# Router and slot ranks once for two images in the first ten of sixteen, with six row buffers

### What does this kernel compute?

```python
x = x + conv_attention(group_norm(x))            # rank-16 linear attention
t = tokens(x)                                    # 16 x 256 tokens, 128 wide
t = t + attention(layer_norm(t))                 # 8 heads of 16, softmax over 256 keys
xf = layer_norm(t)
probs = softmax(xf @ router_w + router_b)        # 8 experts
topk_p, topk_i = top_k(probs, 2)
gates = zeros.at[token, topk_i].set(topk_p)
h = xf @ w1[e] + b1[e]                           # for every expert e
gated = silu(h @ wg[e] + bg[e]) * (h @ wv[e] + bv[e])
y = gated @ w2[e] + b2[e]
t = t + sum_e(gates[:, e] * y)
```

### What does the change do?

For images 0 to 9 the logits of two images go to one tile of four token columns, and the router (softmax sum, two maxima, one-hot rows, mask, running count), the ranks and the slots are computed once for both. From image 10 on every image is a group by itself. The router of a pair starts in an odd step behind the last row sums and goes on into the first half of the next step; new places for `next(route)` are put there. The pair's ranks come at step first+9, so an image is scattered nine steps behind its convolution up to image 7; steps 17 and 18 scatter two images each (8 and 9, 10 and 11), and the rest seven steps behind as before. The row buffers are a ring of six. The logits' maximum `lneg` is taken per image, outside the router. The product of one-hot row and slot is one operation for both choices. Three semaphores of the split of the maxima become one.

```diff
-ROUTE = 22
+PAIRED = 10
+ROUTED = (*((b, 2) for b in range(0, PAIRED, 2)), *((b, 1) for b in range(PAIRED, B)))
+CHOSEN = 15
+SENT = 3
...
+def routed(g):
+    return sum(CHOSEN + TPB * n for _, n in ROUTED[:g])
+def chosen(g):
+    return routed(g) + CHOSEN + TPB * ROUTED[g][1]
+def group_of(b):
+    return next((g, b - first) for g, (first, n) in enumerate(ROUTED) if first <= b < first + n)
+def ranked_at(t):
+    return [g for g, (first, n) in enumerate(ROUTED) if t == first + n + 5 + n]
+def sent_at(t):
+    if t <= PAIRED + 6:
+        return [t - 9] if t >= 9 else []
+    b = {PAIRED + 7: PAIRED - 2, PAIRED + 8: PAIRED}.get(t)
+    return [b, b + 1] if b is not None else [t - 7]
...
-            def scatter_rows(b, q, n):
-
-                done_after(pool, met, (s["route"], b + 1, ROUTE), (s["copy_ok"], b + 1),
-                           (s["tag_ok"], b + 1), (s["gate_ok"], b + 1))
+            def scatter_rows(b, n):
+
+                g, i = group_of(b)
+                done_after(pool, met, (s["copy_ok"], b + 1), (s["tag_ok"], b + 1))
+                pool.wait_ge(s["send"], SENT * (g + 1))
+                pool.wait_ge(s["gate_ok"], g + 1)
                 for k in range(TPB):
                     pool.indirect_dma_start(
-                        out=slots, out_offset=bass.IndirectOffsetOnAxis(ap=dest[q][:, n, k:k + 1], axis=0),
-                        in_=rows[q][:, n, k, :], in_offset=None).then_inc(s[f"row_st{q}"], 16)
+                        out=slots, out_offset=bass.IndirectOffsetOnAxis(
+                            ap=dest[g % 2][:, n, TPB * i + k:TPB * i + k + 1], axis=0),
+                        in_=rows[b % ROW_RING][:, n, k, :], in_offset=None
+                        ).then_inc(s[f"row_st{b % ROW_RING}"], 16)
...
-                if live(t - 7):
-                    scatter_rows(t - 7, o, 0)
+                sent = sent_at(t)
+                for b in sent:
+                    scatter_rows(b, 0)
                 if live(t - 1):
                     lo_parts(t - 1, o)
-                if live(t - 7):
-                    scatter_rows(t - 7, o, 1)
+                for b in sent[:1]:
+                    scatter_rows(b, 1)
                 b, q = t - 3, o
...
                     root(b, q, nm2, ve2, rs2, nb2, "nm2_ok", "ve2_ok", "rs2_ok", "nb2_ok", "tn2_ok")
+                for b in sent[1:]:
+                    scatter_rows(b, 1)
...
-                    rows_sent(act, b - 2, q)
-                    done(act, s["gate_ok"], b - 1)
-                    layer_norm(b, q, rs2, nb2, rows2[q], "nb2_ok", "tn2_ok", "t3_mm")
+                    rows_sent(act, b - ROW_RING)
+                    layer_norm(b, q, rs2, nb2, rows2[b % ROW_RING], "nb2_ok", "tn2_ok", "t3_mm")
...
-                    done(act, s["route"], b, ROUTE, 1)
-                    for k in range(TPB):
-                        act.activation(lexp[q][:, k, :], lg[q][:, k, :], ACT.Exp,
-                                       bias=lneg[q][:, k, :]).then_inc(s["lexp_ok"], 1)
+                    done(act, s["lneg_ok"], b + 1)
+                    g, i = group_of(b)
+                    for k in range(TPB * i, TPB * i + TPB):
+                        act.activation(lexp[g % 2][:, k, :], lg[g % 2][:, k, :], ACT.Exp,
+                                       bias=lneg[g % 2][:, k, :]).then_inc(s["lexp_ok"], 1)
...
-            def router(b, q):
-                n = [0]
+            def logits(b):
+                g, i = group_of(b)
+                v = slice(TPB * i, TPB * i + TPB)
+                done(dve, s["rt_mm"], b + 1)
+                dve.tensor_tensor(lg[g % 2][:, v], W[1][:, 0:TPB * E].rearrange("p (k e) -> p k e", k=TPB),
+                                  along(rb_b, TPB), ALU.add).then_inc(s["lg_ok"], 1)
+                done(dve, s["lg_ok"], b + 1)
+                dve.tensor_reduce(lneg[g % 2][:, v], lg[g % 2][:, v], AX.X, ALU.max,
+                                  negate=True).then_inc(s["lneg_ok"], 1)
+            def router(g):
+                first, images = ROUTED[g]
+                q, nt, n = g % 2, TPB * images, [routed(g)]
+                logs, sums, inv = lexp[q][:, 0:nt], lsum[q][:, 0:nt], linv[q][:, 0:nt]
+                probs, top, hits = prb[q][:, :, 0:nt], gates[q][:, :, 0:nt], hit[q][:, :, 0:nt]
+                wish, first_of, one = pickd[q][:, :, 0:nt], best[q][:, :, 0:nt], onehot[q][:, :, 0:nt]
                 def did(ins):
                     n[0] += 1
                     ins.then_inc(s["route"], 1)
                 def wait():
-                    done(dve, s["route"], b, ROUTE, n[0])
-                did(dve.tensor_reduce(lneg[q][:], lg[q][:], AX.X, ALU.max, negate=True))
-                yield
-                done(dve, s["lexp_ok"], b + 1, TPB)
-                did(dve.tensor_reduce(lsum[q][:], lexp[q][:], AX.X, ALU.add))
+                    dve.wait_ge(s["route"], n[0])
+                done(dve, s["lexp_ok"], first + images, TPB)
+                did(dve.tensor_reduce(sums, logs, AX.X, ALU.add))
                 yield
                 wait()
-                did(dve.reciprocal(linv[q][:], lsum[q][:]))
+                did(dve.reciprocal(inv, sums))
                 yield
                 wait()
-                did(dve.tensor_tensor(prb[q][:, 0], lexp[q][:], over(linv[q][:], E), ALU.mult))
+                did(dve.tensor_tensor(probs[:, 0], logs, over(inv, E), ALU.mult))
                 for c in range(2):
                     yield
                     wait()
                     if c == 1:
-                        did(dve.scalar_tensor_tensor(prb[q][:, 1], onehot[q][:, 0], -2.0, prb[q][:, 0],
+                        did(dve.scalar_tensor_tensor(probs[:, 1], one[:, 0], -2.0, probs[:, 0],
                                                      ALU.mult, ALU.add))
                         yield
                     wait()
-                    did(dve.tensor_reduce(gates[q][:, c], prb[q][:, c], AX.X, ALU.max))
+                    did(dve.tensor_reduce(top[:, c], probs[:, c], AX.X, ALU.max))
                     yield
                     wait()
-                    did(dve.tensor_tensor(hit[q][:, c], prb[q][:, c], over(gates[q][:, c], E), ALU.is_equal))
+                    did(dve.tensor_tensor(hits[:, c], probs[:, c], over(top[:, c], E), ALU.is_equal))
                     yield
                     wait()
-                    did(dve.tensor_tensor(pickd[q][:, c], hit[q][:, c], along(prefer, TPB), ALU.mult))
+                    did(dve.tensor_tensor(wish[:, c], hits[:, c], along(prefer, nt), ALU.mult))
                     yield
                     wait()
-                    did(dve.tensor_reduce(best[q][:, c], pickd[q][:, c], AX.X, ALU.max))
+                    did(dve.tensor_reduce(first_of[:, c], wish[:, c], AX.X, ALU.max))
                     yield
                     wait()
-                    did(dve.tensor_tensor(onehot[q][:, c], pickd[q][:, c], over(best[q][:, c], E), ALU.is_equal))
+                    did(dve.tensor_tensor(one[:, c], wish[:, c], over(first_of[:, c], E), ALU.is_equal))
                 yield
                 wait()
-                did(dve.tensor_tensor(mask[q][:], onehot[q][:, 0], onehot[q][:, 1], ALU.add))
-                did(dve.tensor_tensor(cum[q][:, 0], cum[1 - q][:, 1], mask[1 - q][:, 1], ALU.add))
+                did(dve.tensor_tensor(mask[q][:, 0:nt], one[:, 0], one[:, 1], ALU.add))
+                last = TPB * ROUTED[g - 1][1] - 1 if g else PT - 1
+                did(dve.tensor_tensor(cum[q][:, 0], cum[1 - q][:, last], mask[1 - q][:, last], ALU.add))
+                for k in range(1, nt):
+                    yield
+                    wait()
+                    did(dve.tensor_tensor(cum[q][:, k], cum[q][:, k - 1], mask[q][:, k - 1], ALU.add))
+                assert n[0] == chosen(g)
+                done(dve, s["copy_ok"], first + images)
+                r = first % ROW_RING
+                dve.tensor_copy(row_ring[:, r:r + images, :, :, C].rearrange("p i c k -> p c i k"),
+                                top.rearrange("p c (i k) o -> p c i (k o)", i=images)).then_inc(s["gate_ok"], 1)
                 yield
-                wait()
-                did(dve.tensor_tensor(cum[q][:, 1], cum[q][:, 0], mask[q][:, 0], ALU.add))
-                done(dve, s["copy_ok"], b + 1)
-                dve.tensor_copy(rows[q][:, :, :, C], gates[q][:].rearrange("p c k o -> p c (k o)")
-                                ).then_inc(s["gate_ok"], 1)
-                assert n[0] == ROUTE - 4
-                yield
-            def send_to_slots(b, q):
-                done(dve, s["rank_mm"], b + 1)
-                dve.tensor_tensor(slot[q][:], W[2][:, 0:TPB * E].rearrange("p (k e) -> p k e", k=TPB),
-                                  along(first_slot, TPB), ALU.add).then_inc(s["route"], 1)
-                done(dve, s["route"], b, ROUTE, ROUTE - 3)
-                for c in range(2):
```

(123 more changed lines are left out.)

11 lines of the change are left out of this document (5 added, 6 removed).

### What does the profiler show before the change?

How to read it: one execution, slowest core, us unless ns; L and a number is a source line. 1 busy time by engine, 2 the same in 40 slices (tenths; PEclk the granted TensorE clock), 3 DMA queues, 4 the chain that set the end, 5 groups by cost and what they waited for, 6 DMA issues and landing times.

```text
span 442.8 us, 9475 instructions
## 1 busy us (share of the span) xinstructions
PE 366.6 (83%) x2624; PEld 258.8 (58%) x2624; DVE 288.2 (65%) x1075; ACT 262.3 (59%) x662; POOL 213.6 (48%) x316
## 2 busy tenths in 40 slices
PE   3786898999999999988787876688889889888675
PEld 1453565565656555555443452487777768777575
DVE  3358597999999999999995564055444454454213
ACT  2364578898898889987655321254455444554303
POOL 1133134467666666776555443045655555565600
PEclk9999899999999999999987698699999999999989
DMA  8545566256763363447300014422232223211178
GB/s 269 120 101 148 154 190 166 64 168 180 193 196 109 117 166 102 123 134 193 98 26 27 20 33 120 113 69 74 78 91 74 79 74 90 64 49 40 47 273 302
DMA packets 43481, 52.38 MB, mean 118 GB/s; under 512 B 8339, under 2 KB 36019, under 8 KB 43283
## 3 DMA queue, kind: packets, MB, share of 16 engines
q1 hardware_dynamic: 38470, 41.08, 33.5%
q0 software_dynamic: 4544, 9.38, 6.4%
q10 hardware_dynamic: 416, 1.33, 1.1%
HBM read 33.80 MB, written 19.76 MB: 121 GB/s over the span
## 4 chain that ended last, share of the span: by engine, by line
PE 35%; DVE 19%; ACT 14%; issue 14%; DMA 7%; POOL 4%; another core or an unknown queue 2%; DVEq 1%; SPq 1%; ACTq 1%; POOLq 0%
DVE gT_both L1208 4%; DVE mneg L987 4%; ACT rest L829 3%; PE MX L1253 3%; PE W L1579 3%; DMA prob<-res 2%; ACT prob L623 2%; PE EX L1569 2%; PE MX L1353 2%; PE PV L1569 2%; DVE yb L1216 2%; PE W L1302 2%; PE PV L1275 2%; ACT tn L644 2%
## 5 line engine op out<-in xcount | busy, mean ns | idle before, releaser
L987 DVE TENSOR_REDUCE mneg<-MX 128x2 f32<-128x512 f32 x128 | 83.8, 676 | 5.6 <-PE MX L1253 5.1
L623 ACT ACTIVATE prob<-EX 128x512 f32<-128x512 f32 x128 | 70.9, 598 | 11.4 <-PE EX L1263 10.3
L534 POOL DMA_INDIRECT slots<-rows,dest x64 | 63.2, 988 | 22.2 <-issue 16.4
L1579 PE MATMUL W<-w2s,gT_both 128*128 x312 | 43.9, 284 | 15.4 <-DVE yb L1216 10.0
L1263 PE MATMUL EX<-qst,kst 99*128 99x256 bf16 x256 | 48.3, 285 | 8.0 <-ACT prob L623 5.8
L1253 PE MATMUL MX<-kst,qst 96*128 96x256 bf16 x256 | 49.7, 277 | 6.0 <-DVE mneg L987 4.6
L1579 PEld LDWEIGHTS W<-w2s,gT_both 128*128 128x128 f32 x312 | 38.3, 191 | 26.3 <-issue 25.5
L609 POOL DMA_INDIRECT res<-ys,xt_more x36 | 34.8, 967 | 25.7 <-issue 13.5
L1569 PE MATMUL EX<-xT,Ae_both 128*128 128x256 f32 x156 | 41.0, 386 | 0.0
L1275 PE MATMUL PV<-prob,vaug 128*32 128x256 f32 x512 | 36.0, 401 | 3.3 <-ACT prob L623 2.4
L1200 DVE COPY Ae_both<-A 128x512 f32 x39 | 16.6, 427 | 33.3 <-PE PV L1569 15.7
(11 more groups left out here) (214 smaller groups left out, 812.1 us busy)
## 6 DMA issues: line engine op xcount, KB each, us to landing
qk_parts<-parts SPq DMA_DIRECT2D x16, 384.0 KB
qst<-qk_parts SPq DMA_DIRECT2D x16, 192.0 KB
kst<-qk_parts SPq DMA_DIRECT2D x16, 192.0 KB
xt_more<-slots SPq DMA_DIRECT2D x18, 130.0 KB, 2.1
qst<-qk_parts SPq DMA_DIRECT2D x16, 128.0 KB
kst<-qk_parts SPq DMA_DIRECT2D x16, 128.0 KB
X<-res SPq DMA_DIRECT2D x4, 512.0 KB, 7.4
prob<-res SPq DMA_DIRECT2D x4, 512.0 KB, 8.7
```

Source lines behind the costliest of these rows:

```text
L534: pool.indirect_dma_start(out=slots, out_offset=bass.IndirectOffsetOnAxis(ap=dest[q][:, n, k:k + 1], axis=0), in_=rows[q][:, n, k, :], in_ ...
L623: act.activation(prob[:, h, :, :], EX[h % 2][:], ACT.Exp, scale=SCALE).then_inc(s["ex_ok"], 1)
L987: dve.tensor_reduce(mneg[p][:, 2 * pair:2 * pair + 2, k], MX[c % 2][:], AX.X, ALU.max, negate=True).then_inc(s["mx_ok"], 1)
L1579: mm = pe.matmul(y_b[q][:, u, :], gT[q][:, k, u * P:(u + 1) * P], w2s[:, bass.ds(e, 1), k, :].rearrange("p o c -> p (o c)"), start=(k == 0 ...
```

### How fast was the old version?

| | before |
|---|---|
| median of runs | 441.74 us |
| the profiled execution, its own time | 444.62 us |
| its span | 442.8 us |
| granted TensorE clock, mean | 0.961 |
| PE busy | 366.6 us (83%), 2624 instructions |
| VectorE (DVE) busy | 288.2 us (65%), 1075 instructions |
| ScalarE (ACT) busy | 262.3 us (59%), 662 instructions |
| GpSimd (POOL) busy | 213.6 us (48%), 316 instructions |

### What happened to the run time?

| | before | with the change |
|---|---|---|
| median of ten runs each | 443.91 us | 450.16 us |
| the profiled execution, its own time | 444.62 us | 450.73 us |
| its span | 442.8 us | 448.9 us |
| granted TensorE clock, mean | 0.961 | 0.942 |
| VectorE busy | 288.2 us, 1075 instructions | 280.2 us, 964 instructions |

What follows compares the result with a forecast made beforehand. VectorE was taken as nearly full, with TensorE and ScalarE close behind; 5 us gained over ten steps, less 1 to 1.5 us for steps 17 and 18, gave net 3.5 us: 438.2 us, range 434.0 to 441.9.

Steps and rivals of the forecast that it cites:

- the price of the two late steps: Steps 17 and 18: two rankings topping step 17 and eight GpSimd scatters of about 1 us each cost 1 to 1.5 us.
- VectorE's relief: Image loop: a pair takes 27 small VectorE operations instead of 48, saving 1.7 us per image, about 17 us over ten.
- The gain per step: Ten paired steps: even steps' statistics come 1.4 us earlier, gaining 0.5 us per image on average, 5 us in all.
- The reason that the prediction gave: Behind the layer-norm statistics: ScalarE is full with exps, xn and xs, so statistics 1.4 us earlier find it not free.
- removing VectorE work could not shorten a step by much: Image loop, 140 to 190 us: TensorE and ScalarE are also busy, so at most about 1 us per image.
- the way to the other side: ScalarE and TensorE absorb the ten steps' gain; double steps delay onrm and maxima's parts by 3 us: 444.5 us; slower 0.10.
- waits on the row buffers: Scatters: six row buffers take away waits that cost almost nothing before.

### Why was the prediction wrong?

**The main cause.** The kernel became slower by 1.5% because the scatters of two images, eight instead of four, fall into step 17 and again into step 18. Both steps together took 30.8 us instead of 22.6, against a gain of 1.6 us in the ten steps with paired routers. A kernel with the doubles moved to steps 19 and 20 shows what they cost: compared with the one that differs from it in this alone, steps 17 and 18 fell by 5.6 us and steps 19 and 20 rose by 5.7 us, and the kernel stayed slow (ratio 1.0101). And with routers for single images and only the scatters postponed and doubled, the two steps took 28.3 us, again 5.7 us above the kernel before, and the kernel was slower too (ratio 1.0137, interval 1.0075 to 1.0200).

**The step that failed** is the price of the two late steps. The prediction put the second ranking at the top of step 17 and the eight additional scatters of about 1 us each on GpSimd together at 1 to 1.5 us; they took 8.2 us. The direction of this term was right and its size was not. The eight scatters alone hold GpSimd for 1.27 us each from start to start, 10.2 us in all. The prediction gives no working for its price; it is what would be left if most of them filled idle time. GpSimd has idle time there, but behind its chores: it is one queue, and the scatters stand ahead of the split of the row maxima, the root of the second norm and the next onrm (PV divided by its row sums), each of which TensorE, ScalarE or VectorE wait for. GpSimd's busy share, 57 to 64% between 190 and 260 us of the changed kernel, does not show that.

**How the 8.2 us divide**, as far as shown, each part as the difference of two traces:

- 5.6 us are the doubled scatters, by the kernel with the doubles moved away. Of these, some 4.1 us belong to the scatters themselves, beyond the time that they hold GpSimd: with small GpSimd operations of about the same total in the place of the second image's scatters, steps 17 and 18 took 12.97 and 12.95 us, and with the scatters 15.06 and 15.00 (with four `dest` buffers, which hold the slot numbers that the scatters read, in place of two). The small operations cost the other 1.4 us: without either, the steps took 12.93 and 11.56 us, so all of it lies in step 18. That is GpSimd's lateness, as far as one run with the small operations can tell.
- 1.9 us stayed in step 17 (12.93 us against 10.99) when the doubles were moved away. The kernel with single images had 1.8 us less in the two steps than the one with pairs, so this part goes with the pairs; the second ranking at the top of step 17 accounts for 0.66 us from one `dest` to the next, and TensorE's clock was lower there (below).
- 0.7 us went from the two steps with four dest buffers in place of two (the wait at the top of step 18 was 1.33 us), but the whole time did not fall (450.52 against 450.16 us).

In the traces the 4.1 us go with completions of TensorE that arrive late. The PV group's (the sixteen matmuls that weight the values with the exps) arrives 1.3 to 1.6 us behind the end of the last of six scatters, in each of the nine steps of five kernels that had both such a run and a PV group issued during it, and ScalarE's last two exps wait for it, 2.5 us in step 17 of the changed kernel. Counted from oT they start at 10.8 to 10.9 us in both steps with scatters and four dest buffers, at 10.0 us with the small operations, and at 8.5 us in an undisturbed step 18; so 0.8 to 0.9 of the 2.1 us per step stand there. A second one is the ranking's matmul, which VectorE waits for at the top of the next step: behind step 17 of the kernel with four dest buffers its completion came 1.16 us late, and with the small operations 0.01 us. What holds them back was not found.

**The clock.** Steps 17 and 18 together, first of the kernel before, then of the changed kernel, then of the one with the doubles moved away:

```profile
core 0: us, PE busy (x) PEld busy (x) DVE busy (x) ACT busy (x) POOL busy (x), PEclk, DMA share, GB/s
212.60:235.19 22.59, 17.55 (x151) 9.70 (x149) 19.84 (x85) 13.72 (x34) 12.54 (x22) 0.92 0.24 61
210.68:241.46 30.78, 20.70 (x149) 11.28 (x148) 20.07 (x83) 13.84 (x34) 20.19 (x30) 0.80 0.22 60
208.43:232.92 24.49, 19.88 (x149) 11.14 (x148) 19.98 (x82) 13.71 (x34) 12.54 (x22) 0.79 0.21 56
```

The last two had the same mean granted share, 0.80 and 0.79, and differ by 6.3 us, so the clock is not what makes the doubled steps long. But both are below the 0.92 of the kernel before, and TensorE's busy time is 2.3 us above it even without the doubles: this may be most of the 1.9 us above. In the changed kernel the clock first fell to its lower level, 1.2 GHz, at 212.4 us, ahead of the first additional scatter (215.22 us), and in the kernel before only at 227.4. What brought it down earlier is not shown. The changed kernel's stretches from 190 us on:

```profile
core 0: us, PE busy (x) PEld busy (x) DVE busy (x) ACT busy (x) POOL busy (x), PEclk, DMA share, GB/s
190.00:215.00 25.00, 19.98 (x173) 12.17 (x172) 22.64 (x95) 18.05 (x46) 15.30 (x26) 0.95 0.56 148
215.00:235.00 20.00, 14.30 (x108) 7.79 (x107) 13.46 (x53) 9.23 (x22) 12.85 (x18) 0.81 0.12 39
235.00:260.00 25.00, 19.69 (x118) 10.25 (x114) 11.09 (x63) 10.41 (x27) 14.21 (x22) 0.59 0.09 28
```

Between 205 and 270 us TensorE was granted the lower level for 17 us before and for 31 us after; in the stretch 235 to 260 us the mean granted share fell from 0.73 to 0.59. No run holds the clock and takes the scatters away, so its part of the whole time is open.

**VectorE's relief was oversized.** "1.7 us per image, about 17 us" came from counting 21 operations of a pair at their mean duration of 0.17 us. The trace shows 0.67 us per image less busy time between 140 and 190 us: durations of neighbours overlap, for instance `lsum` from 168.08 for 0.16 us and the next row maximum from 168.15 us in the kernel before, so a small operation behind another costs less than its printed duration.

**The gain per step was oversized.** 0.5 us were counted, 0.16 came. The reason that the prediction gave, that other engines are full right behind, fits the trace: nb, mrow and tn stand as close as before. But it was not ScalarE alone: with its 0.6 us operation xs left out the steps fell by only 0.14 us more, with TensorE at 93% busy. And the pairs had next to no part in the gain: single images with only the scatters postponed had 12.63 us per step, so router pairs gave 0.03 to 0.06 us, and the rest came with the other parts of the change. In step 16 the pairs took more than that back, 13.78 us against 12.07 with single images. From step 5 to step 17 single images took 151.3 us, the changed kernel 152.1 and the kernel before 152.7.

**What was right**: that removing VectorE work could not shorten a step by much; and the way to the other side, double steps that delay other engines. It was given 3 us (which on 441.74 make 444.7, not 444.5) and a slower chance of 0.10; it took 8.2 us, and the measured 450.16 us lie 8.3 us above the top of the range. (2.2 us of that come from the base: the prediction started from a median of 441.74 us, of three runs, and that of ten was 443.91.) That waits on the row buffers were worth little fits the trace of the kernel before, where the ten steps have a single one, 1.08 us of ScalarE at 137.06 us; no run tested the six row buffers by themselves.

### What carries over to other kernels?

Work that is postponed on an in-order queue must be caught up somewhere, and it is priced at the place where the catch-up stands: list what the queue issues behind it, and who waits for that. A queue at 60% busy may have no free microsecond ahead of its next chore. An operation can also cost other engines more than the time that it holds its queue, so try a stand-in of the same length before pricing it by its length: here the stand-ins cost 1.4 us where the scatters cost 5.6. And count a removed small operation from start to start in the timeline, or by the busy time of the stretch, not by its mean duration.

### What did the runs show of the hardware?

- Within a run of them, one indirect scatter of 128 rows of 520 bytes holds GpSimd for 0.96 us, with 0.30 us to the next: 1.27 us, in every kernel here.
- While a run of them lasts, TensorE's completions can come late. The PV group's came 1.5 to 2.9 us behind the recorded end of its matmuls with six in a row, and the last two exps started 1.4 to 1.6 us behind the end of the sixth scatter. With four in a row it came 0.8 us late in step 17 of the kernel before, whose PV group ended 0.3 us behind the fourth scatter, but only 0.05 us late in steps 18 and 19, where it ended over 1 us behind it. With scatters two by two and small GpSimd operations between them it still came 1.1 and 1.5 us late. The ranking's matmul, 0.01 to 0.02 us late in the steps from 195 us on without a scatter beside it, was 0.3 to 1.2 us late with one. An idle time that the profile puts to "remote" in a program on one core can be this.
- Two GpSimd operations on 128x512 numbers in SBUF made a VectorE operation with two operands there last 1.93 instead of 0.17 us. The Trainium skill, "SBUF — State Buffer", section "SBUF: two separate sides", says that "the shared pair is an exclusive lock, not a bandwidth split", held for the whole instruction by whichever started first, and that a VectorE operation with two SBUF inputs takes part in it against a GpSimd operation that reads SBUF. By that rule the trace agrees in that VectorE stood for the whole of the GpSimd work: it ended 0.04 us behind the pair. It does not show that the first to start wins: in step 18 of the same run the VectorE operation was recorded at 230.76 us, 0.25 us ahead of the pair, and still took 2.32 us and ended behind it. The powers of 128x2 numbers used in a later run did no such harm (VectorE operations beside them took 0.15 to 0.17 us), and are the better way to make GpSimd late.
